# A recommendation tower on one core: index load on ScalarE's queue, tables loaded in pieces, wider product strips in quarter 0, and eight tables instead of five fetched by matmul in quarter 2

## The chip, the cores and the metric

The kernel runs on one core of one Trainium2 chip. The metric is the device time of one execution in microseconds (us); the time of a kernel is the median of its runs. TensorE is PE in the profile, VectorE is DVE, ScalarE is ACT, GpSimd is POOL and SyncE is SP. The suffix q (SPq, ACTq, PEq) is an engine's queue of instructions.

## The reference: what is computed

```
e  = stack([tbl_f[ids[:, f]] for f in range(26)], axis=1)    # [512, 26, 32]: 26 embedding rows a sample
x1 = einsum('bik,bjk,hij->bhk', e,  e, W1) + b1              # 128 maps from all pairs of fields
x2 = einsum('bik,bjk,hij->bhk', x1, e, W2) + b2              # 128 maps from (map, field)
z  = sum(concat([x1, x2], axis=1), axis=-1)                  # [512, 256]
h  = relu(concat([z, dense_ctx], axis=1) @ W_top1 + b_top1)  # 272 -> 512
h  = relu(h @ W_top2 + b_top2)                               # 512 -> 256
y  = h @ W_top3                                              # [512, 1]
```

Everything is float32. Tables have 1,000 to 125,000 rows of 32 numbers.

## The kernel before, in words

The batch of 512 is cut into four quarters (NQ = 4) of 128 samples. All engines run programs of their own that meet at semaphores; there is no planner, and the order of the work on each engine is the order in which it is written.

**Weights, once.** PE multiplies W2, field by field (26 steps `l`), with `w1_pairs`, the symmetric sums of W1 that DVE builds from `w1_sb`. ACT copies each step's 128x352 result from PSUM to `vmat` (L626), DVE folds `vmat` (`fold_v`, 71 additions on line L748 and the last two on L870), and PE transposes the folded weights (`turn_weights`, L434), ACT copying them out (L655). `fold_v` needs all 26 results; `turn_weights` waits for `v_folded`. `keep_warm` (L351) are products of the identity that nobody reads: WARM_LOADS of them at the start, WARM_LISTS before the first lists.

**Embeddings.** Most fields come by one indirect DMA each on POOL (`emb`, L323): fields in three parts, U (8 fields), V (8) and A (10). The eight small tables of SMALL can come in another way. A table of 1,000 or 1,250 rows lies in SBUF as 100 or 125 partitions of ten rows (`table_sb`, L281). DVE makes a one-hot matrix from the ids (`marks_of`, L708 to L720), PE multiplies it with the table (`candidates_of`, L346, five or eight products of 320 columns), and DVE masks the ten candidates and adds them up (`fetch`, L773, L748, L788). Quarters in WIDE take all eight tables this way ("marked"), the others the first five; the rest is gathered by POOL. For quarter 0 the ids are spread over the partitions by PE (`spread_ids`, L358, ident[0:9] against 9 rows of ids); for quarters 1 to 3 a DMA on SP repeats them (`ids_row`, L288). At step l = FETCH_AT of the weights PE turns to `candidates_of(0)`; before step l = LAY_AT, ACT turns to `lay(0, 0)`.

**Each quarter.** DVE transposes the embeddings into `emb_t` (L793: `first_group`, `second_group`, `last_group`) and forms products of pairs (L801, L827). ACT lays squares and a block diagonal into `diag` (`lay`, L581 to L585; `lay_first` lays U and V, `lay_last` A). `diag` is zeroed once, one half by ACT (two `clear`, L606) and the other by DVE (L880); its ones are set on L885. PE then runs the lists: 8 `list_one` (L421, 108 moving columns, 128 output rows in four strips of HC = 32) and 4 `list_two` (L405, 44 columns), in the order LISTS. ACT copies each out (L538, L548). SP moves the pair sums to other partitions with 13 DMAs as soon as the last `list_two` is out (L300 to L305). `z_of` multiplies `sums1` (L443) and `sums2` (L446), then waits for SP's moves and multiplies `gram` (L453 to L455). ACT's `copy_z` (L555, L557) brings z to SBUF. The tower of a quarter runs inside the next quarter's lists: `mlp_first` (L469, L470) at FIRST_AFTER, `mlp_second` (L492) at SECOND_AFTER, `mlp_third` at THIRD_AFTER.

PE's order around a quarter: `candidates_of(2)` stands after `z_of(0)` and ahead of the lists of quarter 1, `candidates_of(3)` after `z_of(1)`; `candidates_of(1)` after the lists of quarter 0, ahead of `turn_weights`. On ACT, after the lists of quarter q, come `lay_first(q+1)`, `lay_last(q+1)`, `copy_z(q)`. Two conditions that are already in the code and that a longer WIDE switches on for quarter 2:

```
if q in WIDE and q > 1:               # candidates_of
    pe.wait_ge(z2_ready, q - 1)
    pe.wait_ge(z1_ready, q - 1)
...
if q + 2 in WIDE:                     # mlp_first
    pe.wait_ge(masked_ready, until(q + 3))
```

Of the kernel before, what the change touches and what calls it, by code (L numbers as in the profile page):

```python
# [12 lines left out]
P = 128  # L13
# [87 lines left out]
def build(nc, ids, ids_of, marks, tables, dense_t, w1, w2_t, columns, w_top1, w_top2, y):  # L101
    with ExitStack() as ctx:
# [12 lines left out]
        ids_small, ids_small_f = early[0:NF, 0:P].bitcast(I32), early[0:NF, P:2 * P]  # L115
# [3 lines left out]
        ids_row = [None, *(sb(f"ids_row{q}", [NA, len(marked(q)) * P], I32) for q in range(1, NQ))]  # L119
        hot_of_quarter = [hot_first[:], *(r[:].bitcast(F32) for r in ids_row[1:])]  # L120
# [48 lines left out]
        LISTS = [(two, n - two) for n in range(T1) for two in (False, True) if not two or 1 <= n < 1 + T2]  # L169
        FIRST_AFTER, SECOND_AFTER, THIRD_AFTER = (True, 0), (True, 2), (False, 7)  # L170
# [3 lines left out]
        small_in = sem("small_in")  # L174
        small_cast = sem("small_cast")
# [92 lines left out]

        y_out = z1_bank[0:1, 3 * P:4 * P]

        @block.sync
        def _(sp):
            ids_q = ids.rearrange("(q p) f -> p q f", p=P)
            sp.dma_start(idx[:, 0], ids_q[:, 0]).then_inc(ids_in[0], 16)
# [54 lines left out]
        def _(pe):  # L329
            def candidates_of(q):  # L330

                if q == 0:
                    pe.wait_ge(tables_in, 16 * NALL)
# [23 lines left out]
            for j, f in enumerate(marked(0)):  # L357
                mm = nc.tensor.matmul(spread_ids(j), at(ident[0:NF], f - OF, (0, NA)), ids_small_f[:], start=True, stop=True)  # L358
# [176 lines left out]
        def _(act):  # L535
# [62 lines left out]
            def w2_of(c):  # L598
                ls = slice(FIRST[c], FIRST[c] + N_OF[c])
                act.dma_start(w2_sb[:, ls], w2_t[:, ls]).then_inc(w2_in[c], 16)  # L600

            act.dma_start(w1_sb[:], w1).then_inc(w1_in, 16)
            w2_of(0)

            def clear(i):
                nc.scalar.activation(at(diag[:], i * CLEAR, (1, CLEAR)), at(zero[:], 0, (0, CLEAR)), ACT.Copy).then_inc(cleared, 1)  # L606

            act.wait_ge(zero_made, 1)
            clear(0)
            w2_of(1)  # L610
# [6 lines left out]
            w2_of(2)  # L617
            clear(1)
            for l in range(F):
                if l == LAY_AT:  # L620
                    act.wait_ge(emb_turned, 1)
                    act.wait_ge(cleared, 3)
                    act.wait_ge(ones_made, 2)
                    lay(0, 0)
# [10 lines left out]
            for q in range(NQ):  # L635
# [34 lines left out]
        def _(dve):  # L670
            nc.vector.memset(zero[:], 0.0).then_inc(zero_made, 1)
            nc.vector.memset(wt1_d[:], 0.0).then_inc(padded, 1)
            nc.vector.memset(dense[:], 0.0).then_inc(padded, 1)
            dve.wait_ge(small_in, 16)
            nc.vector.tensor_copy(ids_small_f[:], ids_small[:]).then_inc(small_cast, 1)
# [23 lines left out]
            def marks_of(q):  # L699
# [18 lines left out]
                nc.vector.tensor_scalar(hot_first[:, 0:n * P], ids_row[q][:], marks_sb[0:NA, 0:1], None, ALU.is_ge).then_inc(hot_steps, 1)  # L718
                dve.wait_ge(hot_steps, q + 2)
                nc.vector.scalar_tensor_tensor(hot_of_quarter[q], ids_row[q][:], marks_sb[0:NA, 1:2], hot_first[:, 0:n * P], ALU.is_le,  # L720
                                               ALU.mult).then_inc(hot_ready, 1)

            for i in range(2):
# [224 lines left out]
```

## Time and profile before

| | |
|---|---|
| median of 3 runs | 151.21 us (151.2 to 155.47) |
| profiled execution, its own time | 150.92 us |
| its span, first to last instruction | 149.1 us |
| busy: PE, PE weight loads, POOL, DVE, ACT | 135.1, 117.3, 85.9, 91.7, 83.6 us |
| chain that ended last: PE, SP queue, DMA, ACT, issue | 60%, 14%, 10%, 10%, 4% |

The profiled execution took 150.92 us, 1.8 us of it outside the span, and lies 0.3 us under the median; all stretches below are of this execution. A float32 product shows as two instructions of the same form, so a list_one of 4 times 4 strips is 32 rows of PE.

### The profile page before, as it was taken

The numbers are of one execution on the slowest core, as the hardware profiler recorded it, in microseconds if no ns is written. First come the engines' busy times: TensorE is split into PE (matmuls) and PEld (weight loads), VectorE is DVE, ScalarE is ACT, GpSimd is POOL, SyncE is SP. The second block draws the span as 40 slices with busy tenths as digits, with TensorE's granted clock in tenths as the row PEclk, the third lists the DMA queues.
The fourth block names the chain that finished last, engine by engine and source line by source line (L and its number), as shares of the span: only waits on it lengthen the run. The fifth ranks groups of instructions, "written<-read, shape, count | busy, mean of one in ns | idle before, by whom it ended". The sixth has DMA issues, their size and how long they took to land.

```text
span 149.1 us, 5517 instructions
## 1 busy us (share of the span) xinstructions
PE 135.1 (91%) x2404; PEld 117.3 (79%) x2404; DVE 91.7 (61%) x276; ACT 83.6 (56%) x183; POOL 85.9 (58%) x87
## 2 busy tenths in 40 slices
PE   5999799799786797999999998999999899999992
PEld 5866466367685666997989898799989799989991
DVE  2698499999999998999970953757048603000000
ACT  5716407989763429596453799045489844450031
POOL 1777777777779877877777778777774000000000
PEclk9999999999999999999999999999999999999999
DMA  4994455930111411100101411100151000040000
GB/s 152 314 268 130 118 104 101 262 85 12 18 18 24 99 22 24 13 13 13 15 15 18 103 36 24 17 17 15 17 115 24 9 7 4 4 103 12 9 4 1
DMA packets 9998, 8.81 MB, mean 59 GB/s; under 512 B 3173, under 2 KB 8661, under 8 KB 9974
## 3 DMA queue, kind: packets, MB, share of 16 engines
q1 hardware_dynamic: 6806, 5.07, 13.4%
q0 software_dynamic: 2592, 1.33, 7.4%
q10 hardware_dynamic: 576, 2.05, 3.9%
q8 instruction: 19, 0.31, 0.9%
q14 instruction: 5, 0.04, 0.1%
HBM read 6.67 MB, written 0.00 MB: 45 GB/s over the span
## 4 chain that ended last, share of the span: by engine, by line
PE 60%; SPq 14%; DMA 10%; ACT 10%; issue 4%; DVE 0%
PE bank L421 15%; PE bank L346 9%; PE bank L443 8%; SPq L305 8%; DMA table_sb<-in_tbl 7%; PE bank L405 7%; PE bank L371 5%; PE bank L492 4%; ACT diag L585 4%; ACT wgt L655 3%; DMA gram<-sums_raw 2%; SPq L300 2%; PE bank L469 2%; SPq L281 2%; PE bank L470 2%
## 5 line engine op out<-in xcount | busy, mean ns | idle before, releaser
L323 POOL DMA_INDIRECT emb<-in_tbl,idx x81 | 85.2, 1051 | 27.3 <-issue 24.4
L538 ACT ACTIVATE sums<-bank 128x432 f32<-128x432 f32 x32 | 17.0, 533 | 23.1 <-PE bank L421 23.1
L443 PE MATMUL bank<-sums,wgt 128*128 128x128 f32 x208 | 24.3, 277 | 1.6 <-ACT sums L538 0.8
L443 PEld LDWEIGHTS bank<-sums,wgt 128*128 128x128 f32 x208 | 23.5, 192 | 2.8 <-ACT sums L538 1.7
L585 ACT ACTIVATE diag<-emb_t 32x256 f32<-32x256 f32 (+1 forms) x48 | 24.1, 502 | 0.4
L371 PE MATMUL bank<-w_pairs,sums 128*128 128x352 f32 x52 | 18.0, 506 | 1.1 <-ACT v_or_prod L626 1.1
L626 ACT ACTIVATE v_or_prod<-bank 128x352 f32<-128x352 f32 x26 | 11.6, 465 | 12.0 <-PE bank L371 9.9
L421 PE MATMUL bank<-diag,prod 128*32 128x108 f32 x512 | 15.0, 263 | 2.4 <-issue 1.4
L748 DVE TENSOR_TENSOR v_or_prod<-v_or_prod 128x40 f32<-128x40 f32 (+18 forms) x71 | 16.8, 324 | 0.3
L371 PEld LDWEIGHTS bank<-w_pairs,sums 128*128 128x128 f32 x52 | 10.8, 211 | 7.8 <-issue 1.7
L793 DVE STREAM_TRANSPOSE emb_t<-emb 128x256 f32<-128x256 f32 (+3 forms) x24 | 8.0, 369 | 13.0 <-DMA emb<-in_tbl,idx 13.0
L421 PEld LDWEIGHTS bank<-diag,prod 128*32 128x32 f32 x512 | 12.8, 110 | 3.4 <-issue 3.2
L421 PE MATMUL bank<-diag,v_or_prod 128*32 128x108 f32 x512 | 15.0, 262 | 0.0
L421 PEld LDWEIGHTS bank<-diag,v_or_prod 128*32 128x32 f32 x512 | 12.5, 109 | 1.0 <-issue 0.4
L912 DVE TENSOR_SCALAR h_sb<-bank,cols_sb 128x128 f32<-128x128 f32 x1 | 0.4, 351 | 21.0 <-PE bank L500 21.0
L346 PE MATMUL bank<-table_sb,ids_row 100*128 100x320 f32 (+1 forms) x30 | 8.7, 434 | 0.8 <-ACT sums L538 0.8
L801 DVE TENSOR_TENSOR prod<-emb_t 128x256 f32<-128x256 f32 (+3 forms) x26 | 9.2, 413 | 0.1
L801 DVE TENSOR_TENSOR v_or_prod<-emb_t 128x256 f32<-128x256 f32 (+3 forms) x26 | 9.1, 415 | 0.1
L548 ACT ACTIVATE sums_raw<-bank 96x352 f32<-96x352 f32 x16 | 7.4, 462 | 3.0 <-PE bank L405 1.5
L346 PEld LDWEIGHTS bank<-table_sb,ids_row 100*128 100x128 f32 (+1 forms) x30 | 5.5, 190 | 3.0 <-issue 1.1
L405 PE MATMUL bank<-diag,prod 128*32 128x44 f32 x384 | 7.1, 205 | 0.5 <-issue 0.5
L405 PEld LDWEIGHTS bank<-diag,prod 128*32 128x32 f32 x384 | 6.8, 110 | 0.7 <-issue 0.7
(99 smaller groups left out, 189.9 us busy)
## 6 DMA issues: line engine op xcount, KB each, us to landing
emb<-in_tbl,idx POOLq DMA_INDIRECT x81, 3.0
sums<-sums_raw SPq DMA_DIRECT2D x8, 160.0 KB
sums<-in_w_t ACTq DMA_DIRECT2D x2, 512.0 KB, 4.5
wt<-in_W_top SPq DMA_DIRECT2D x2, 512.0 KB, 8.6
ids_row<-in_ids_of SPq DMA_DIRECT2D x3, 312.5 KB
sums<-in_w_t ACTq DMA_DIRECT2D x1, 640.0 KB, 7.9
gram<-sums_raw SPq DMA_DIRECT2D x40, 8.0 KB
table_sb<-in_tbl SPq DMA_DIRECT2D x4, 156.2 KB
```

Of the source, the lines that this page charges most:

```text
L305: sp.dma_start(gram[r:r + NUV, int(a >= GRAM0)], sums2_raw[RAW2:ROWS2, a]).then_inc(gram_moved, 16)
L323: nc.gpsimd.indirect_dma_start(out=emb[:, q, f * K:(f + 1) * K], out_offset=None, in_=tables[ORDER[f]], in_offset=bass.IndirectOffsetOnAxi ...
L346: nc.tensor.matmul(candidates(q, j), hot_of_quarter[q][0:n, j * P:(j + 1) * P], table_sb[0:n, j], start=True, stop=True).then_inc(candidat ...
L371: nc.tensor.matmul(bank[l % 4][:, 0:NCOL], w2_sb[:, ORDER[l], :], w1_pairs[:], start=True, stop=True).then_inc(v_filled, 1)
L405: mm = nc.tensor.matmul(sum2_banks[n % 2][r:r + HC, o:o + W2], weights(q, t, col, HC), moving(q, t, A0), start=True, stop=True)
L421: mm = nc.tensor.matmul(sum1_banks[n % 3][r:r + HC, o:o + W1], weights(q, t, r, HC), moving(q, t, 0), start=True, stop=True)
L443: nc.tensor.matmul(z2_bank[:, 0:P], wgt1[:, l, :], sums1[:, l, :], start=(l == 0), stop=False)
L538: nc.scalar.activation(sums1[:, :, n * G1 * NG:(n + 1) * G1 * NG].rearrange("p l (t g) -> p l t g", g=NG), sum1_banks[n % 3][:, 0:G1 * W1] ...
L585: last = nc.scalar.activation(diag[rows, q % 2, :, l0:l0 + n, g].rearrange("p t f b -> p f t b"), fields(rows), ACT.Copy)
L626: nc.scalar.activation(at(vmat, l * NCOL, (1, NCOL)), bank[l % 4][:, 0:NCOL], ACT.Copy).then_inc(v_out, 1)
L748: return nc.vector.tensor_tensor(dst, dst, term, ALU.add)
L801: return nc.vector.tensor_tensor(at(prods[q % 2], 2 * (LIST1[c] + d * N_OF[c]), (2, n), (2 * NP, SQ // 2), (1, 2)), at(et, SLOT[c] * SQ, ( ...
```

## The change

- SP's first DMA, `idx[:, 0]` (the ids of quarter 0 that POOL's gathers need), goes to ACT's queue, ahead of `w1`. All that follows on SP comes one place earlier.
- A table of 125 partitions is loaded as two DMAs, of 112 and of 13 partitions (12 table DMAs, not 8). `ids_row` is filled on 128 partitions, not 125; quarter 2 has eight fields of it, in two DMAs.
- The W2 parts for l = 8 to 15 and l = 16 to 25 go from ACT's queue to SP's, behind the tables. ACT no longer issues between its copies.
- WARM_LOADS is 8 (was 6). `spread_ids` runs over 128 rows of ids (zeroed by DVE, 9 of them filled), not 9.
- FETCH_AT is 8 (was 10). On DVE `marks_of(0)` comes ahead of the digits of the ids (L726 to L741).
- `diag` is zeroed by ACT alone: four `clear`, the last two at l = 8. DVE's zeroing of 3456 columns goes; the ones are set in two halves, the second behind `marks_of(1)`.
- In quarter 0 `list_one` uses strips of 64 output rows, so half as many instructions.
- LISTS: `list_two(n)` follows `list_one(n)` directly, so the last `list_two` comes one `list_one` earlier; SECOND_AFTER is the place behind the last `list_two` (three, not two). `mlp_first` comes after two lists, not three.
- WIDE = (0, 2): quarter 2 too fetches eight tables by matmul. POOL has 78 gathers, not 81; `candidates_of(2)` has eight products, waits for `copy_z(0)`, and `mlp_first(0)` waits for all of their masks. ACT runs `copy_z(0)` between `lay_first(1)` and `lay_last(1)`.

```diff
-WIDE = (0,)
-WARM_LOADS, WARM_LISTS = 6, 10
+PIECES = {125: ((0, 112), (112, 125)), 100: ((0, 100),)}
+WIDE = (0,2)
+WARM_LOADS, WARM_LISTS = 8, 10
-FETCH_AT, LAY_AT = 10, 17
+FETCH_AT, LAY_AT = 8, 17
...
-        LISTS = [(two, n - two) for n in range(T1) for two in (False, True) if not two or 1 <= n < 1 + T2]
-        FIRST_AFTER, SECOND_AFTER, THIRD_AFTER = (True, 0), (True, 2), (False, 7)
+        LISTS = [(two, n) for n in range(T1) for two in (False, True) if not two or n < T2]
+        FIRST_AFTER, SECOND_AFTER, THIRD_AFTER = (True, 0), (True, 3), (False, 7)
...
-            sp.dma_start(idx[:, 0], ids_q[:, 0]).then_inc(ids_in[0], 16)
...
-                n = ROWS[f] // RP
-                sp.dma_start(table_sb[0:n, j], tables[f].rearrange("(a b) k -> a (b k)", b=RP)).then_inc(tables_in, 16)
+                rows = tables[f].rearrange("(a b) k -> a (b k)", b=RP)
+                for a, b in PIECES[ROWS[f] // RP]:
+                    sp.dma_start(table_sb[a:b, j], rows[a:b]).then_inc(tables_in, 16)
+            for c in range(1, 3):
+                sp.dma_start(w2_sb[:, w2_of(c)], w2_t[:, w2_of(c)]).then_inc(w2_in[c], 16)
...
-                                             [[0, NA], [B, n], [1, P]])).then_inc(row_in[q], 16)
+                                             [[0, P], [B, n], [1, P]])).then_inc(row_in[q], 16)
...
-                mm = nc.tensor.matmul(spread_ids(j), at(ident[0:NF], f - OF, (0, NA)), ids_small_f[:], start=True, stop=True)
+                mm = nc.tensor.matmul(spread_ids(j), at(ident[:], f - OF, (0, NA)), ids_small_f[:], start=True, stop=True)
...
+                strip = HC if q else 2 * HC
...
-                    for r in range(0, P, HC):
-                        mm = nc.tensor.matmul(sum1_banks[n % 3][r:r + HC, o:o + W1], weights(q, t, r, HC),
+                    for r in range(0, P, strip):
+                        mm = nc.tensor.matmul(sum1_banks[n % 3][r:r + strip, o:o + W1], weights(q, t, r, strip),
...
+            act.dma_start(idx[:, 0], ids_q[:, 0]).then_inc(ids_in[0], 16)
             act.dma_start(w1_sb[:], w1).then_inc(w1_in, 16)
...
             for l in range(F):
+                if l == FETCH_AT:
+                    clear(2).then_inc(cleared, 1)
+                    clear(3).then_inc(cleared, 1)
                 if l == LAY_AT:
...
                 if q + 1 < NQ:
                     lay_first(q + 1)
+                if q + 2 in WIDE:
+                    copy_z(q)
+                if q + 1 < NQ:
                     lay_last(q + 1)
-                copy_z(q)
+                if q + 2 not in WIDE:
+                    copy_z(q)
...
-            marks_of(0)
-            nc.vector.memset(diag[:, 1], 0.0).then_inc(cleared, 1)
...
+            ones_of(0)
             fetch(0)
             first_group(0)
             marks_of(1)
+            ones_of(1)
             second_group(0)
```

## Rows read from the trace of the kernel before

**Rows 1.** Chain that ended last, in order of time: start, us, what.

```profile
6.40 11.13 DMA table_sb<-in_tbl
...
43.65 0.50 issue
...
46.51 1.38 issue
...
54.28 0.45 PE bank L434 x4
...
67.43 2.70 PE bank L346 x10
...
72.51 0.42 PE bank L469 x2
72.93 0.22 PE bank L470 x2
```

**Rows 2.** PE's waits between 60 and 120 us: in total, times, longest.

```profile
PE bank L453 <- DMA gram<-sums_raw: 1.2, 2, 0.7
```

**Rows 3.** Timeline of the start: start, us, engine, line, operation, count, idle before.

```profile
1.52 2.93 PE L351 MATMUL bank<-ident 128*128 128x128 f32 x12 [1.52 <-POOL ident L315]
4.65 3.77 PE L358 MATMUL bank<-early,ident 9*125 9x128 f32 x16 [0.20 <-DVE early L675]
5.82 1.64 ACT L606 ACTIVATE diag<-zero 128x1728 f32<-128x1728 f32 x1 [0.21 <-issue]
17.58 4.58 PE L346 MATMUL bank<-table_sb,hot_first 125*128 125x320 f32 x16 [1.08 <-DMA table_sb<-in_tbl]
22.79 4.01 ACT L626 ACTIVATE v_or_prod<-bank 128x352 f32<-128x352 f32 x7 [5.80 <-PE bank L371]
26.59 1.16 POOL L323 DMA_INDIRECT emb<-in_tbl,idx  x1 [0.30 <-issue]
33.69 0.72 DVE L793 STREAM_TRANSPOSE emb_t<-emb 128x320 f32<-128x320 f32 x2
38.88 1.81 PE L421 MATMUL bank<-diag,prod 128*32 128x108 f32 x64 [1.05 <-ACT diag L585]
```

**Rows 4.** Timeline, around the turn from quarter 0 to quarter 1.

```profile
51.16 0.89 DVE L870 TENSOR_TENSOR two_fields<-v_or_prod 128x320 f32<-128x320 f32 x2
...
57.58 0.89 DVE L720 SCALAR_TENSOR_TENSOR ids_row<-ids_row,marks_sb,hot_first 125x640 f32<-125x640 int32 x1
...
58.84 0.60 DVE L793 STREAM_TRANSPOSE emb_t<-emb 128x256 f32<-128x256 f32 x2
...
61.15 0.46 ACT L581 ACTIVATE v_or_prod<-emb_t 128x256 f32<-128x256 f32 x1 [1.63 <-DVE emb_t L793]
...
66.36 0.51 ACT L582 ACTIVATE v_or_prod<-emb_t 128x320 f32<-128x320 f32 x1
...
70.06 1.79 PE L421 MATMUL bank<-diag,v_or_prod 128*32 128x108 f32 x64
```

**Rows 5.** Timeline around the start of quarter 3's lists.

```profile
112.84 1.04 POOL L323 DMA_INDIRECT emb<-in_tbl,idx  x1 [0.30 <-issue]
...
115.40 0.74 DVE L793 STREAM_TRANSPOSE emb_t<-emb 128x320 f32<-128x320 f32 x2 [0.59 <-DMA emb<-in_tbl,idx]
...
116.56 2.23 ACT L585 ACTIVATE diag<-emb_t 32x320 f32<-32x320 f32 x4
...
119.13 1.80 PE L421 MATMUL bank<-diag,v_or_prod 128*32 128x108 f32 x64
```

**Rows 6.** Busy by stretch: PE, PEld, DVE, ACT, POOL; PEclk, DMA share, GB/s.

```profile
4.00:6.00 2.00, 1.80 (x9) 1.51 (x8) 1.69 (x19) 1.19 (x5) 1.35 (x2) 1.00 1.02 379
12.00:14.00 2.00, 2.00 (x8) 1.32 (x7) 1.39 (x1) 1.35 (x3) 1.39 (x3) 1.00 0.37 114
8.35:12.00 3.65, 3.65 (x7) 2.18 (x7) 3.49 (x7) 0.93 (x2) 2.73 (x4) 1.00 0.90 258
12.00:16.50 4.50, 4.50 (x15) 2.62 (x13) 3.56 (x9) 3.25 (x7) 3.28 (x5) 1.00 0.40 123
```

More of the change, by code:

```diff
@@ L114, in build @@
         y_sb = early[0:1, :]
-        ids_small, ids_small_f = early[0:NF, 0:P].bitcast(I32), early[0:NF, P:2 * P]
+        ids_small, ids_small_f = early[0:NF, 0:P].bitcast(I32), early[:, P:2 * P]
         low_f, quot, quot_big, quot_rp = (
@@ L118, in build @@
         hot_first = sb("hot_first", [NA, NALL * P])
-        ids_row = [None, *(sb(f"ids_row{q}", [NA, len(marked(q)) * P], I32) for q in range(1, NQ))]
-        hot_of_quarter = [hot_first[:], *(r[:].bitcast(F32) for r in ids_row[1:])]
+        ids_row = [None, *(sb(f"ids_row{q}", [P, len(marked(q)) * P], I32) for q in range(1, NQ))]
+        hot_of_quarter = [hot_first[:], *(r[0:NA].bitcast(F32) for r in ids_row[1:])]
         marks_sb = sb("marks_sb", [P, 2 + RP])
@@ L174, in build @@
         small_in = sem("small_in")
+        small_cleared = sem("small_cleared")
         small_cast = sem("small_cast")
@@ L267, in spread_ids, with w2_of @@
             return bank[4 + j // 4][0:NA, j % 4 * P:(j % 4 + 1) * P]
+        def w2_of(c):
+            return slice(FIRST[c], FIRST[c] + N_OF[c])
         y_out = z1_bank[0:1, 3 * P:4 * P]
+        ids_q = ids.rearrange("(q p) f -> p q f", p=P)
         @block.sync
         def _(sp):
-            ids_q = ids.rearrange("(q p) f -> p q f", p=P)
-            sp.dma_start(idx[:, 0], ids_q[:, 0]).then_inc(ids_in[0], 16)
             sp.dma_start(ids_small[:], ids_of[:, 0:P]).then_inc(small_in, 16)
@@ L332, in candidates_of @@
                 if q == 0:
-                    pe.wait_ge(tables_in, 16 * NALL)
+                    pe.wait_ge(tables_in, 16 * sum(len(PIECES[ROWS[f] // RP]) for f in SMALL))
                 pe.wait_ge(hot_ready, q + 1)
@@ L596, in lay_last, with clear @@
                 lay(q, 2).then_inc(last_diag_ready, 1)
-            def w2_of(c):
-                ls = slice(FIRST[c], FIRST[c] + N_OF[c])
-                act.dma_start(w2_sb[:, ls], w2_t[:, ls]).then_inc(w2_in[c], 16)
+            def clear(i):
+                return nc.scalar.activation(at(diag[:], i * CLEAR, (1, CLEAR)), at(zero[:], 0, (0, CLEAR)), ACT.Copy)
+            act.dma_start(idx[:, 0], ids_q[:, 0]).then_inc(ids_in[0], 16)
             act.dma_start(w1_sb[:], w1).then_inc(w1_in, 16)
-            w2_of(0)
-            def clear(i):
-                nc.scalar.activation(at(diag[:], i * CLEAR, (1, CLEAR)), at(zero[:], 0, (0, CLEAR)), ACT.Copy).then_inc(cleared, 1)
+            act.dma_start(w2_sb[:, w2_of(0)], w2_t[:, w2_of(0)]).then_inc(w2_in[0], 16)
             act.wait_ge(zero_made, 1)
-            clear(0)
-            w2_of(1)
+            clear(0).then_inc(cleared, 1)
             act.wait_ge(w1_in, 16)
@@ L616, in _ @@
             nc.scalar.activation(w1_pairs[:, ONES:ONES + 1], b1, ACT.Copy).then_inc(squares_laid, 1)
-            w2_of(2)
-            clear(1)
+            clear(1).then_inc(cleared, 1)
             for l in range(F):
+                if l == FETCH_AT:
+                    clear(2).then_inc(cleared, 1)
+                    clear(3).then_inc(cleared, 1)
                 if l == LAY_AT:
                     act.wait_ge(emb_turned, 1)
-                    act.wait_ge(cleared, 3)
-                    act.wait_ge(ones_made, 2)
+                    act.wait_ge(cleared, 4)
+                    act.wait_ge(ones_made, 1)
                     lay(0, 0)
@@ L717, in marks_of @@
                 dve.wait_ge(candidates_filled, until(1))
[L718 removed]
+                nc.vector.tensor_scalar(hot_first[:, 0:n * P], ids_row[q][0:NA], marks_sb[0:NA, 0:1], None, ALU.is_ge).then_inc(hot_steps, 1)
                 dve.wait_ge(hot_steps, q + 2)
[L720 removed]
+                nc.vector.scalar_tensor_tensor(hot_of_quarter[q], ids_row[q][0:NA], marks_sb[0:NA, 1:2], hot_first[:, 0:n * P], ALU.is_le,
                                                ALU.mult).then_inc(hot_ready, 1)
+            marks_of(0)
             for i in range(2):
@@ L877, in fold_v, with ones_of @@
                 last.then_inc(v_folded, 1)
-            marks_of(0)
-            nc.vector.memset(diag[:, 1], 0.0).then_inc(cleared, 1)
-            nc.vector.memset(at(prods[0], 2 * ONES, (2 * NP, SQ // 2), (1, 2)), 1.0)
-            dve.wait_ge(cleared, 3)
-            for i in range(2):
+            def ones_of(i):
+                dve.wait_ge(cleared, 2 * i + 2)
                 for g in range(NG):
```

6 lines of the change are left out of this document (5 added, 1 removed).

## The prediction, made before the changed kernel ran

> **What bounds the kernel now.** I read the chain that ended last first, since PE is busy 91% of the span and the question is where it is not. From 67.43 on the chain is almost all PE; what breaks it is a short wait for SP's moves of `gram` in quarters 1 and 2 [rows 1, 2]. Before that the chain runs over three other things: the table load that lands 11.1 us after its last issue and lets `candidates_of(0)` start at 17.58 [rows 1, 3]; ACT, which from 22.79 copies weight results and lays quarter 0 without a pause until the lists start at 38.88 [rows 3]; and, inside the lists of quarter 0, two stretches of 0.50 and 1.38 us in which PE waits for nothing shown [rows 1]. Then I read the timeline for the engines beside that chain. DVE runs from the candidates of quarter 0 through `fold_v` to 52.05 and on to 58.47 with next to no wait [rows 4], so it is a second chain of nearly the same length. POOL is a third: its last gather is issued at 112.84, quarter 3 is laid at 118.79 (116.56 + 2.23), and its lists start at 119.13 [rows 5]. Whatever brings PE forward by more than 0.4 us must bring POOL's gathers forward as well.
>
> **The start, to the lists of quarter 0.** Call C the start of `candidates_of(0)`, 17.58 now. It needs three things.
>
> (a) The tables. While they alone are under way, at 12 to 14 us, the DMA share is 0.37 and 114 GB/s flow, against 1.02 and 379 GB/s at 4 to 6 us [rows 6]: about six of 16 engines carry them. Pieces of 112 partitions should use all. Bytes up to the last table: w1 338 KB, one W2 part 512 KB, tables 1,125 KB, 2.0 MB; at 300 GB/s (a value between 258 and 379 [rows 6]) 6.6 us from about 2.5. Twelve issues in place of eight end near 7.6 on SP (eight take 3.85 us, from 2.5 on). With 3 to 4.5 us from issue to landing, as w1 and the first W2 part had, the tables are there at 10.7 to 12.1; I take 11.5, since (b) ends later anyway. If the pieces do nothing it stays 17.5. The Trainium skill, in "DMA: Bandwidth & Descriptors" (Why a DMA increments its semaphore by 16 and not by 1), says that a DMA uses the largest number of engines up to 16 that divides its slowest dimension, so 5 for 125 partitions, 10 for 100, 16 for 112. The share of 0.37 agrees with 5 to 10 engines; by the page the load on the fullest engine falls from 179 KB of tables to 92 KB, which would put the landing near 10.
>
> (b) The first eight weight products. The seven rows of 8.35 to 12.00 are 0.52 us each and the 15 of the next 4.50 us 0.30 [rows 6]. The identity products at the start show the slow pace too: 12 in 2.93 us [rows 3], where the tower's later take 0.22 for two [rows 1]. The granted clock reads 1.00 throughout, but the spacing is that of the 1.2 GHz level until 12.0 and of 2.4 GHz after. Ahead of the rise stood 3.65 us of 128-row products; ahead of these, 3.77 us of 9-row products had left it low. Now 16 identity rows (3.9 us at 0.244) end at 5.4, and the spread follows over 128 rows. At the high level from there on, the spread takes 16 x 0.12 = 1.9 us, the weights start at 7.3 and eight of them (0.585 each, two rows) end at 12.0. With the trace's own behaviour, the spread takes 3.8 us again, the weights start at 9.2 and run their first stretch at the low pace as in 8.35 to 12.00, and the eighth ends at 15.7. A rise within the spread lies between, at some 13. I take the near end, since the added rows are of the form that stood ahead of the rise.
>
> (c) The marks: DVE starts them with the spread's end and takes 3.0 us, to 10.4 (12.2 in the cold case). The digits follow on DVE (1.5 us) and are ready before the first candidate.
>
> So C = 12.3, bounds 12.0 to 15.7, and 17.6 if the tables do not move. W2's second and third part land after the tables; they are needed at C + 4.6 and eight products later, which covers them. POOL's ids are issued at the same time as before, one queue over, so the gathers keep their times. w1 is issued 0.42 us later, covered by the spread. The two `clear` at l = 8 cost ACT 3.3 us [rows 3] inside its 5.8 us of idle; DVE's 2.94 us of zeroing goes from a stretch that waited for the tables anyway: both nothing.
>
> ACT after C: before, from C to the lists 21.3 us (38.88 - 17.58). Two more copies stand in it, 2 x 0.57, so 22.5: lists at 34.8, 4.1 earlier. DVE after C: 16.1 us to the transpose of the A fields (33.69 [rows 3]), plus 0.5 for the ones: 28.9. But the last gather of quarter 0 is issued at 26.59 [rows 3] and a gather lands some 2.5 us later (112.84 to 115.40 [rows 5]), so 29.2, not 33.69: 4.5 earlier.
>
> **Quarter 0's lists.** Half of the `list_one` instructions go. The two unexplained stretches, 1.88 us, lie where PE runs most instructions in a microsecond; the same lists broken up by the tower's products in later quarters have 0.35 at most. I take them for the fetch of instructions and let them go whole (bounds 0 to 1.9). The work itself: four strips of 32 take 0.84 us for 32 rows, and one stream of 108 columns at the pace of the 128-column products costs two rows of 0.1 for each of 4 t, 0.80; so no change, bounds -0.3 to +0.9 us in the quarter. Against it: a change of form costs, 0.42 us for the first pair of `mlp_first` against 0.22 [rows 1], so 0.1 to 0.2 each, eight times: 1.0, where strips of one width may have changed for nothing. "TensorEngine Tiling (Array Packing)" of the Trainium skill (Key Properties) states that a change of tiling mode drains TensorE; the 0.42 agrees. By that rule the wide strips cost here; without it the end of `candidates_of(1)` would be 1.0 earlier. Sum: 15.4 us from the lists to `turn_weights` at 54.28 become 14.5, so 49.3.
>
> DVE: from the A transpose to the end of `fold_v` 18.36 us (33.69 to 52.05), so 47.6: PE, at 49.3, is the later one. PE's turn to z1 takes 13.15 us (54.28 to 67.43 [rows 1]): z1 at 62.4. DVE goes on with `fetch(1)` and `marks_of(2)`, 6.42 us to 58.47 [rows 4], with eight fields in place of five +0.86 (1.43 x 3/5): 54.9. ACT starts `lay_first(1)` 2.3 us behind that (58.84 to 61.15) and takes 5.2 (to 66.36): 62.4 [rows 4].
>
> **The turn to quarter 1.** Here the change adds a wait. Behind it on PE are the eight candidates and all lists of quarter 1; on ACT `lay_last(1)` is queued behind `copy_z(0)`. Both z and `lay_first` end at 62.4, the two copies take 0.7, candidates start at 63.1, against 67.43. Eight take 2.63 x 8/5 = 4.2, not 2.63: lists at 67.4, against 70.06 [rows 4]. `lay_last(1)`, 2.7 us from 63.1, is hidden by the 4.2 of candidates, and so is DVE's mask work; `mlp_first(0)` waits for masks that are 0.5 us behind PE's last candidate, while two lists of 1.5 us lie between. Head start left: 2.7 us of 4.1 to 5.3; 1.6 went to three more candidates, 0.7 to the wait.
>
> **Quarters 1 to 3.** The last `list_two` is out earlier by one `list_one` (0.85) and by `mlp_second` (2.0): 2.85 us, more than the waits for `gram`, 1.2 us in two quarters [rows 2], which vanish; PE is next late. Quarter 3 has no such wait. POOL: three gathers less, 3 x 1.25 = 3.75 us. The floor for quarter 3's lists is 118.8 - 3.75 = 115.0; PE comes at 119.13 - 2.7 - 1.2 = 115.3. So the eight tables are needed for the gain, and the two limits end together.
>
> Sum: 2.7 + 1.2 = 3.9 us, less 0.2 for the near-tie in quarter 3: 3.7. The profiled 150.92 becomes 147.2; on the median of 151.21, 147.5 (-2.4%).
>
> **Rivals.**
>
> *The clock rises late or not at all with the spread* (C = 15.7). While DVE's chain leads, the lists of quarter 1 start at C + 54.8, here 70.5, 0.4 later than now; with 1.2 from `gram`, 150.4. For it: the rise came only behind the weights' own products. Against: the rows of the spread are now of 128 partitions, like those ahead of the rise.
>
> *The stretches without a cause stay, or wide strips are slower.* PE reaches `turn_weights` up to 2 us later; z1 at 64.4, lists at 69.4: 149.5.
>
> *The new turn eats more than it is given* (slower). Price: 1.6 us for three candidates, 0.7 for the wait, 0.9 for longer marks, before `lay_first(1)`. It decides from C = 16.4 on, where the lists start at 71.2 and the 1.2 of `gram` is used up. If table landing does not move, C = 17.6, lists 72.4, and the time 152.4. For it: the ids, W2 and twelve tables now share SP's queue. Against: the low DMA share while tables are late.
>
> *More than I count*: PE is early enough that only the gathers hold quarter 3, lists at 115.0 or, with gathers that run faster, 114.5: 146.7.
>
> **Chances.** Forecast 0.5 (146.9 to 148.3), late clock 0.17, slow strips or stretches 0.13, the turn 0.12, more gain 0.08. Under 2% nothing here can be told from no change; the line is at 148.2. Faster by over 2%: most of 0.5 and the 0.08, 0.53. Within: 0.42. Slower by over 2%, above 154.2, needs the turn and slow strips together: 0.05. The range goes from 146.4 to 151.2, which leaves out the turn's rival and little else.
>
> **What would show it.** Weight products at 0.3 us a row from about 7.3; candidates of quarter 0 at 12 to 13 with the wait for tables gone; A transpose of quarter 0 at 29.2, waiting for a gather; lists at about 34.8, 67.4 and 115.3; no stretch over 0.5 us without a cause in quarter 0; no wait of PE for `gram`; in front of `candidates_of(2)` a wait of about 0.7 us for ACT. Wrong it would be if DVE's fold started no earlier, if strips of 64 took over 0.9 us a list, or if quarter 3 still waited for gathers.

## The result

The changed kernel takes 148.16 us (median of 4 runs, 147.85 to 148.49), the kernel before, run beside it, 151.31. The ratio is 0.976, 95% interval 0.972 to 0.980: faster by 2.4%. This ratio, and those below, are the estimate on record and need not equal the quotient of the two medians, which is 0.979 here. Forecast were 147.5 us and a factor of 0.976: the ratio is met, the median lies 0.7 us above the forecast and inside its range of 146.4 to 151.2.

The profiled execution took 147.85 us with a span of 146.1, against 150.92 and 149.1: 3.07 us, where the forecast had 3.7. Where they came from, read at the places that the prediction named:

| place | before | forecast | after |
|---|---|---|---|
| C, start of `candidates_of(0)` | 17.58 | 12.3 | 12.56 |
| lists of quarter 0 | 38.88 | 34.8 | 35.05 |
| `turn_weights`, first product | 54.1 | 49.3 | 48.99 |
| lists of quarter 1 | 70.06 | 67.4 | 67.30 |
| lists of quarter 3 | 119.13 | 115.3 | 115.51 |
| from there to the end of the span | 29.97 | 29.97 | 30.59 |

The start of the changed kernel answers to [rows 3]. Timeline: start, us, engine, line, operation, count, idle before.

```profile
1.52 3.62 PE L360 MATMUL bank<-ident 128*128 128x128 f32 x16 [1.52 <-POOL ident L324]
2.71 1.10 POOL L332 DMA_INDIRECT emb<-in_tbl,idx  x1 [1.24 <-DMA idx<-in_ids]
4.97 1.91 PE L367 MATMUL bank<-early,ident 128*125 128x128 f32 x16
6.72 4.90 PE L380 MATMUL bank<-w_pairs,sums 128*128 128x352 f32 x16
12.02 3.16 ACT L611 ACTIVATE diag<-zero 128x1728 f32<-128x1728 f32 x2
12.56 4.58 PE L355 MATMUL bank<-table_sb,hot_first 125*128 125x320 f32 x16 [0.94 <-DMA sums<-in_w_t]
22.00 0.64 DVE L810 STREAM_TRANSPOSE emb_t<-emb 128x256 f32<-128x256 f32 x2 [1.08 <-DMA emb<-in_tbl,idx]
30.38 0.73 DVE L810 STREAM_TRANSPOSE emb_t<-emb 128x320 f32<-128x320 f32 x2
35.05 1.01 PE L432 MATMUL bank<-diag,prod 128*64 128x108 f32 x16 [1.06 <-ACT diag L596]
```

The spread takes 1.91 us in place of 3.77, eight weight products 4.9 in 16 rows (0.31 a row), and PE's wait ahead of the candidates names W2 (`sums<-in_w_t`), not the tables. The two clears lie in ScalarE's idle. The turn to quarter 1 answers to [rows 4]:

```profile
47.51 0.88 DVE L887 TENSOR_TENSOR two_fields<-v_or_prod 128x320 f32<-128x320 f32 x2
56.91 0.46 ACT L592 ACTIVATE v_or_prod<-emb_t 128x256 f32<-128x256 f32 x1 [2.51 <-DVE emb_t L810]
61.92 0.39 PE L466 MATMUL bank<-sums,wgt 128*128 128x128 f32 x2
62.40 0.27 ACT L568 ACTIVATE z_sb<-bank 128x128 f32<-128x128 f32 x1
62.81 4.55 PE L355 MATMUL bank<-table_sb,ids_row 125*128 125x320 f32 x16 [0.50 <-ACT z_sb L568]
67.30 0.76 PEld L432 LDWEIGHTS bank<-diag,v_or_prod 128*32 128x32 f32 x32 [0.44 <-issue]
```

The wait for `copy_z(0)` is there and costs PE 0.50 us; ScalarE's `lay_first(1)` and PE's z end within 0.3 us of each other, the tie that was forecast. PE's waits from 60 us on answer to [rows 2]:

```profile
PE bank L454 <- ACT sums L549: 0.8, 3, 0.4
PE bank L414 <- issue: 0.8, 1, 0.8
PE bank L432 <- issue: 0.7, 1, 0.7
PE bank L355 <- ACT z_sb L568: 0.5, 1, 0.5
```

No wait for `gram` is left, but two stretches in which PE waits for nothing shown have come up, of 0.68 us in quarter 1 and 0.78 in quarter 3. The second, at 124.16, lies in the last row of the table and is why that is 0.62 longer than before; the kernel before has no such stretch there. Quarter 3 answers to [rows 5]:

```profile
108.69 1.04 POOL L332 DMA_INDIRECT emb<-in_tbl,idx  x1 [0.30 <-issue]
111.18 0.74 DVE L810 STREAM_TRANSPOSE emb_t<-emb 128x320 f32<-128x320 f32 x2 [0.20 <-DMA emb<-in_tbl,idx]
113.17 2.20 ACT L596 ACTIVATE diag<-emb_t 32x320 f32<-32x320 f32 x4
115.51 1.00 PE L432 MATMUL bank<-diag,v_or_prod 128*32 128x108 f32 x32
```

ScalarE lays until 115.37, PE's z ends near 115.4 and the lists start at once: a tie of laying and PE. The gathers are 0.8 us behind it. In the five experiments in which PE waited for this laying behind a gather (1, 2, 8, 11 and 12), the lists start 3.50 to 3.53 us after the transpose; here 111.18 + 3.5 would be 114.7, against 115.51.

### The profile page after: what moved, and what is told of

Same layout as the page of the kernel before. It is cut to its first block, busy times and chain, and to the rows that moved or that the text cites. A ratio compares the mean times of both kernels' runs of the same rounds, so it can differ in the third digit from the quotient of the medians.

```text
span 146.1 us, 5295 instructions
## 1 busy us (share of the span) xinstructions
PE 134.0 (92%) x2286; PEld 116.4 (80%) x2286; DVE 91.2 (62%) x280; ACT 85.7 (59%) x185; POOL 84.2 (58%) x84
## 4 chain that ended last, share of the span: by engine, by line
PE 53%; DVE 23%; DMA 8%; ACT 5%; POOL 5%; issue 4%; DVEq 0%
PE bank L432 15%; PE bank L454 12%; DVE v_or_prod L765 9%; DMA emb<-in_tbl,idx 7%; PE bank L414 6%; PE bank L355 5%; POOL emb L332 5%; PE bank L503 4%; DVE prod L818 3%; ACT diag L596 2%; PE bank L457 2%; PE bank L480 2%; DVE emb_t L810 2%; PE bank L481 2%; DVE prod L844 2%
## 5 line engine op out<-in xcount | busy, mean ns | idle before, releaser
L332 POOL DMA_INDIRECT emb<-in_tbl,idx x78 | 83.6, 1071 | 24.7 <-issue 23.5
L380 PE MATMUL bank<-w_pairs,sums 128*128 128x352 f32 x52 | 16.0, 461 | 1.1 <-ACT v_or_prod L635 1.1
L432 PE MATMUL bank<-diag,v_or_prod 128*32 128x108 f32 x512 | 15.7, 263 | 0.8 <-issue 0.7
L432 PE MATMUL bank<-diag,prod 128*32 128x108 f32 (+1 forms) x384 | 14.9, 263 | 1.1 <-ACT diag L596 1.1
L810 DVE STREAM_TRANSPOSE emb_t<-emb 128x256 f32<-128x256 f32 (+3 forms) x24 | 8.0, 371 | 11.5 <-DMA emb<-in_tbl,idx 11.5
L380 PEld LDWEIGHTS bank<-w_pairs,sums 128*128 128x128 f32 x52 | 9.7, 190 | 6.7 <-ACT v_or_prod L635 1.7
L635 ACT ACTIVATE v_or_prod<-bank 128x352 f32<-128x352 f32 x26 | 11.6, 465 | 5.6 <-PE bank L380 3.2
L432 PEld LDWEIGHTS bank<-diag,prod 128*32 128x32 f32 (+1 forms) x384 | 12.6, 119 | 2.1 <-issue 1.7
L355 PE MATMUL bank<-table_sb,ids_row 100*128 100x320 f32 (+1 forms) x36 | 10.4, 436 | 1.3 <-ACT sums L549 0.8
L355 PEld LDWEIGHTS bank<-table_sb,ids_row 100*128 100x128 f32 (+1 forms) x36 | 6.6, 189 | 4.1 <-issue 1.7
L790 DVE TENSOR_TENSOR v_or_prod<-bank,mask 128x320 f32<-128x320 f32 x13 | 6.3, 491 | 4.8 <-PE bank L355 4.4
L414 PE MATMUL bank<-diag,v_or_prod 128*32 128x44 f32 x384 | 7.2, 204 | 0.8 <-issue 0.8
```

The lines of the kernel that those rows point to most:

```text
L332: nc.gpsimd.indirect_dma_start(out=emb[:, q, f * K:(f + 1) * K], out_offset=None, in_=tables[ORDER[f]], in_offset=bass.IndirectOffsetOnAxi ...
L355: nc.tensor.matmul(candidates(q, j), hot_of_quarter[q][0:n, j * P:(j + 1) * P], table_sb[0:n, j], start=True, stop=True).then_inc(candidat ...
L380: nc.tensor.matmul(bank[l % 4][:, 0:NCOL], w2_sb[:, ORDER[l], :], w1_pairs[:], start=True, stop=True).then_inc(v_filled, 1)
L414: mm = nc.tensor.matmul(sum2_banks[n % 2][r:r + HC, o:o + W2], weights(q, t, col, HC), moving(q, t, A0), start=True, stop=True)
L432: mm = nc.tensor.matmul(sum1_banks[n % 3][r:r + strip, o:o + W1], weights(q, t, r, strip), moving(q, t, 0), start=True, stop=True)
L635: nc.scalar.activation(at(vmat, l * NCOL, (1, NCOL)), bank[l % 4][:, 0:NCOL], ACT.Copy).then_inc(v_out, 1)
```

## The experiments

All edits are on the changed kernel. Ratios are to the kernel before on the same chip; its median was 151.4 in experiments 1 to 4, 151.7 in 5 to 8 and 153.2 in 9 to 12, so times are compared by ratio or by the profiled execution. With four executions of most kernels the intervals are wide, and in most cases it is the profiled execution that decides between two theories.

**1. Strips of 32 in quarter 0.**

```diff
-                strip = HC if q else 2 * HC
+                strip = HC
```

> The changed kernel with strips of 32 in quarter 0 too (256 rows of list_one in place of 128 twice). Theory A (the stretches without a cause are late blocks of PE's instructions, every 256 of them): stretches of 0.5 to 1.4 us come back inside quarter 0's lists, about 2 us in sum, while a pair of list_one and list_two falls from 1.74 to 1.49 us (four pairs, 1.0 us); the turn to the folded weights moves from 48.7 to about 49.7, the lists of quarter 1 from 67.3 to about 68.1, the time to 148.7 (ratio to before 0.981). Rival B (the stretches had another cause and went for another reason): no stretch, PE 1.0 us earlier, then held by DVE and ScalarE, which end their part at the same moment as PE now: 148.1 (0.976).

Measured: 148.86 us, ratio 0.981 (0.967 to 0.995), span 146.9. PE's waits for nothing in quarter 0:

```profile
39.83 0.43 PE L414 MATMUL bank<-diag,prod 128*32 128x44 f32 x16 [0.32 <-issue]
43.83 2.80 PE L432 MATMUL bank<-diag,prod 128*32 128x108 f32 x99 [1.29 <-issue]
```

The profile decides for theory A; the interval covers the 0.976 of rival B as well. Two stretches, 1.6 us, are back, and the candidates of quarter 2 start at 64.08 and not 62.81. (At quarter 3's lists another 0.62 us is a wait for laying, behind a last gather issued at 110.64 and not 108.69.) How many instructions stand ahead of each stretch tells the cause. The windows from 0 to the middle of a stretch count, in brackets, the instructions of PE and PEld up to there (the two columns behind the length); first the kernel before, then the changed one, then this experiment:

```profile
0.00:43.90 43.90, 38.68 (x348) 28.36 (x349) 36.11 (x121) 27.47 (x56) 31.23 (x36) 1.00 0.52 134
0.00:47.00 47.00, 41.03 (x476) 30.58 (x477) 39.11 (x131) 29.25 (x59) 33.91 (x38) 1.00 0.49 126
```

```profile
0.00:75.00 75.00, 67.47 (x855) 54.00 (x856) 66.91 (x216) 49.26 (x100) 57.75 (x57) 1.00 0.36 93
0.00:123.90 123.90, 114.84 (x2002) 98.32 (x2003) 90.83 (x279) 79.72 (x169) 84.24 (x84) 1.00 0.28 68
```

```profile
0.00:39.70 39.70, 35.14 (x349) 26.29 (x349) 33.45 (x121) 30.11 (x57) 29.80 (x32) 1.00 0.57 152
0.00:43.70 43.70, 37.85 (x477) 28.76 (x477) 37.34 (x137) 31.61 (x60) 33.33 (x34) 1.00 0.53 140
```

697 and 953 instructions before, 698 and 954 here: 256 apart, at the same count in two different programs, and in the changed kernel 1711 is 1014 further on than 697, and 4005 is 2294 further on than 1711: four and nine times some 255. Counted like this, 29 of the 32 stretches without a cause in the profiles of all fourteen kernels stand a whole multiple of 255 behind 697, to within ten instructions. Experiments 3, 4 and 5 have theirs after the same 1711 and 4005 as the changed kernel, in 3 some 8 us later. The other three, one of 0.16 us in experiment 6 and two of 0.36 us ahead of `turn_weights` in 8 and 11, stay open.

So PE's instructions come in blocks of 256. The page of the changed kernel's profile lists 18 transfers of an instruction queue, 0.29 MB, so 16 KB each, and its 4572 products and weight loads are 17.9 times 256; before there were 19 and 4808 (18.8). A stretch is then the wait for a block that lists used up faster than it came: in the kernel before PE ran the 256 instructions from 44.16 on in 2.34 us and went on 3.72 us after that start, in this experiment 2.71 and 4.00 us. The Trainium skill, in "Runtime: NRT & Kernel Launch" (Instruction fetch mechanics), gives blocks of 256 instructions too, and says that crossing one is mostly hidden. Here the traces differ where strips stand close: crossing took up to 1.38 us. Most other crossings show nothing.

**2. Five tables in quarter 2.**

```diff
-WIDE = (0,2)
+WIDE = (0,)
```

> WIDE = (0,): quarter 2 fetches five tables again, 81 gathers, copy_z(0) back behind lay_last(1), no wait ahead of candidates_of(2). Theory A (GpSimd's gathers are a floor for quarter 3): last gather issued 3 x 1.25 later than 108.7, so 112.4, lists of quarter 3 at about 118.2 in place of 115.5, although quarter 1 starts its lists some 2 us earlier: 150.8 (ratio 0.996). Rival B (gathers have slack; the three products, 1.6 us, and the wait, 0.5, are a pure cost): 146.0 (0.966).

Measured: 150.88 us, ratio 0.990 (0.985 to 0.995), span 148.3. PE ends its work for quarter 2 early and then waits for quarter 3 to be laid:

```profile
114.35 0.74 DVE L810 STREAM_TRANSPOSE emb_t<-emb 128x320 f32<-128x320 f32 x2 [1.50 <-DMA emb<-in_tbl,idx]
117.86 1.01 PE L432 MATMUL bank<-diag,v_or_prod 128*32 128x108 f32 x32 [2.29 <-ACT diag L596]
```

The line says diag, but the transpose ahead of it waited for a gather, the last of 81, issued at 111.89. Theory A, with the lists of quarter 3 at 117.86 where 118.2 was forecast; the time came out better than its 0.996 and far from rival B's 0.966. Three more products, 1.6 us of candidates in quarter 1, buy 2.35 us in quarter 3.

**3. Tables in one piece.**

```diff
-PIECES = {125: ((0, 112), (112, 125)), 100: ((0, 100),)}
+PIECES = {125: ((0, 125),), 100: ((0, 100),)}
```

> Tables of 125 partitions in one DMA each, as before; all else of the change stays. Theory A (pieces bring the tables 5 us earlier and the start of candidates_of(0), C, decides): C at about 17.0 instead of 12.6, DVE no longer waits 1.1 us for the U gathers, lists of quarter 1 at about 70.7 instead of 67.3: 151.3 (ratio 1.000). Rival B (W2 leaving the way of the tables did it, not the pieces): C stays under 13.5, 148.3 (0.979).

Measured: 155.46 us, ratio 1.020 (1.005 to 1.035), span 154.5: dearer than either theory, and slower than the kernel before. C came at 18.39 (17.0 expected). What ended last there was not a table but the second part of W2, which stands behind the tables in SP's queue; it was issued at 6.55 and landed 11.8 us later. Then:

```profile
18.39 7.56 PE L355 MATMUL bank<-table_sb,hot_first 125*128 125x320 f32 x16 [5.53 <-DMA sums<-in_w_t]
12.50:18.30 5.80, 0.36 (x2) 0.00 (x0) 0.61 (x7) 3.80 (x4) 4.28 (x6) 0.94 0.99 238
18.40:25.40 7.00, 7.00 (x15) 4.60 (x16) 2.94 (x6) 0.00 (x0) 5.30 (x6) 0.57 0.96 257
```

After 5.5 us without a product the granted clock (the third number from the end) is 0.57 of full, the 1.2 GHz level for nearly all of the stretch, and the candidates take 7.56 us in place of 4.58. The kernel before waited there for 1.1 us alone, since it did ten weight products first, the first seven rows of them at the pace of the low level; a faster start needs the faster tables, or it pays twice.

**4 and 5. The spread over nine rows; and with six warm loads as well.**

```diff
-                mm = nc.tensor.matmul(spread_ids(j), at(ident[:], f - OF, (0, NA)), ids_small_f[:], start=True, stop=True)
+                mm = nc.tensor.matmul(spread_ids(j), at(ident[0:NF], f - OF, (0, NA)), ids_small_f[0:NF], start=True, stop=True)
-WARM_LOADS, WARM_LISTS = 8, 10       # the second kernel only
+WARM_LOADS, WARM_LISTS = 6, 10
```

> The spread over 9 rows of ids again, with 8 warm loads kept; all else of the change stays. Theory A (nine-row products leave TensorE at 1.2 GHz): spread 3.8 us, weight products at 0.58 us a row for some 3.6 us, C at about 15.5 instead of 12.6, of which the U gathers' wait hides 1.1: lists of quarter 1 at 69.1, 149.9 (ratio 0.990). Rival B (two more identity products are what lifted the clock): 2.4 GHz from about 5 us on, C 12.6, 148.1 (0.976).

> Spread over nine rows and six warm loads, both as before; all else of the change stays. The nine-row kernel of the last series gave a broad set of times (148.7 to 152.6) with one profile in which the clock had risen at 5 us. Theory A (nine rows leave the clock low, and eight loads lift it only in some executions): with six it stays low as before, weight products at 0.58 us a row until about 12, C at 15.5, 150.5 to 151 (ratio 0.995). Rival B (the spread of nine rows is not what matters): 148.2 to 148.6.

Measured: 151.01 us (148.66 to 152.57 in 10 runs), ratio 0.993 (0.985 to 1.000), and 150.33 us (148.47 to 151.5), 0.992 (0.986 to 0.997). The profiled execution of the first is one in which the clock had risen after the identity products, and C is 13.57, of which 1.68 us are the wait for W2; in the second it had not:

```profile
1.52 3.43 PE L360 MATMUL bank<-ident 128*128 128x128 f32 x16 [1.52 <-POOL ident L324]
4.88 2.01 PE L367 MATMUL bank<-early,ident 9*125 9x128 f32 x16
```

```profile
1.52 2.93 PE L360 MATMUL bank<-ident 128*128 128x128 f32 x12 [1.52 <-POOL ident L324]
4.38 3.77 PE L367 MATMUL bank<-early,ident 9*125 9x128 f32 x16
8.08 8.00 PE L380 MATMUL bank<-w_pairs,sums 128*128 128x352 f32 x16
15.92 4.49 PE L355 MATMUL bank<-table_sb,hot_first 125*128 125x320 f32 x16
```

So the profile of the first speaks for rival B and its times for theory A. For the second, theory A holds: C at 15.92 (15.5 expected) and a ratio of 0.992 whose interval has A's 0.995 in it and not B's times. By the ratios, 128 rows in the spread are worth some 2.5 us in the median; in the best executions (148.66 and 148.47) much less. Between the two kernels no difference can be told, and what lifted the clock in one execution and not in another is not shown.

**6. Tables in one piece, but TensorE kept busy.**

```diff
# and PIECES as in 3
             for l in range(F):
+                if l == FETCH_AT:
+                    keep_warm(20, 7)
```

> Tables whole as in the run before, but TensorE fills its wait ahead of candidates_of(0) with 20 identity products (about 4.7 us). Theory A (of the 7.3 us that whole tables cost, 3.0 are the low clock after 5.5 us of idle: candidates took 7.56 us in place of 4.58): C stays near 18.4, candidates take 4.6 us, the time is 152.5 (ratio 1.003). Rival B (the low clock is an effect of the execution, not of the wait): 155.5.

Measured: 153.22 us, ratio 1.019 (1.006 to 1.031), span 151.0.

```profile
11.82 4.63 PE L360 MATMUL bank<-ident 128*128 128x128 f32 x40
16.95 4.58 PE L355 MATMUL bank<-table_sb,hot_first 125*128 125x320 f32 x16 [0.51 <-DMA sums<-in_w_t]
```

The candidates are back at 4.58 us with nothing else changed: their 3.0 us in experiment 3 were the clock. It is not the luck of one execution: the granted clock over the whole span was 0.976 to 0.978 in all four executions of experiment 3 and 1.00 in all four here. The span is 3.5 shorter, with 1.4 of it from data that came at 16.95. By ratio the two kernels can't be told apart, though their medians are 2.2 us apart, and both are dearer than expected (1.003 here).

**7. Candidates ahead of W2's wait.**

```diff
-                for c in range(3): ...wait for w2_in[c]...
                 if l == FETCH_AT:
                     candidates_of(0)
+                for c in range(3): ...wait for w2_in[c]...
```

> The changed kernel with candidates_of(0) ahead of the wait for W2's second part at l = 8, so that only tables and marks hold C. Theory A (that wait sets C at 12.56, but DVE waits for the U gathers until 22.0 behind it and ScalarE ends its part at the same time): C at 11.6 to 12.0, the lists of quarter 0 still at about 35.0: no change, 148.1 (ratio 0.976 to 0.978). Rival B (everything behind C moves with C): 147.3 (0.972).

Measured: 147.71 us, ratio 0.979 (0.968 to 0.990), span 145.8. No difference to the changed kernel can be told, and the interval covers both theories. In the profiled execution the spread took 3.13 us and not 1.91, the eighth product ended at 12.8 and C is 12.79 (11.6 to 12.0 expected), so what the edit was to show is not shown there. It does show that C is then free of any wait for data.

**C decides one for one.** Over the kernels whose quarter 2 is wide and whose lists of quarter 0 are those of the changed kernel, the start of `candidates_of(2)` follows C:

| kernel | C | `candidates_of(2)` | difference |
|---|---|---|---|
| changed | 12.56 | 62.81 | 50.25 |
| 7 | 12.79 | 62.91 | 50.12 |
| 4 (nine rows) | 13.57 | 63.81 | 50.24 |
| 5 (nine rows, six loads) | 15.92 | 66.07 | 50.15 |
| 6 (kept busy) | 16.95 | 67.24 | 50.29 |
| 3 (in one piece) | 18.39 | 71.61 | 53.22 |

50.2 us over a range of 4.4, and 3.0 more where the clock had fallen. Experiments 9 and 10, whose order of lists differs, have 50.29 and 50.63; experiment 1, with its two stretches, has 51.44. The forecast's C + 54.8 for the lists, less 4.2 for eight candidates, is C + 50.6.

**8 to 12. The order of the lists, and attempts at more.**

```diff
# 9: the order of before
+        LISTS = [(two, n - two) for n in range(T1) for two in (False, True) if not two or 1 <= n < 1 + T2]
# 9, 10 and 8: mlp_second one list_two earlier
+        FIRST_AFTER, SECOND_AFTER, THIRD_AFTER = (True, 0), (True, 2), (False, 7)
# 8, 11, 12: candidates ahead of W2's wait as in 7, the tower's weights late, quarter 0's lists two and two
+            sp.wait_ge(emb_turned, 3)
             sp.dma_start(wt1[:], ...)
+        LISTS_OF = lambda q: LISTS if q else [(t, n) for n0 in (0, 2) for t in (False, True) for n in (n0, n0 + 1)] + [(False, n) for n in range(4, T1)]
# 12
+                strip = HC if q and n < 4 else 2 * HC
```

> Four edits on the changed kernel: candidates_of(0) ahead of W2's wait; the tower's weights loaded only when quarter 0 is transposed, so that they do not delay the U gathers; quarter 0's lists two and two (four changes of strip width, not eight); mlp_second one place earlier again. Theory A: C 11.7, DVE without its wait of 1.1 us, turn to the folded weights 1.1 earlier, lists of quarter 1 at 66.0 in place of 67.3, the stretches of 0.68 and 0.78 us in quarters 1 and 3 mostly gone, gathers holding quarter 3's lists at 114.7 or later: 146.6 (ratio 0.968). Rival B (the blocks of instructions come late wherever lists stand close, and the moves of gram are needed again): no more than 0.5 gained, 147.7.

> The order of lists and of the tower's products as before (LISTS, SECOND_AFTER), all else of the change stays. Theory A (the new order took away 1.2 us of waits for gram in quarters 1 and 2 and gave back 1.1 us of late instruction blocks in quarters 1 and 3): waits for gram of 0.5 and 0.7 us are back, stretches without a cause at most 0.4, time 148.3 (ratio 0.979). Rival B (the stretches are there in either order): 149.3 (0.986).

> New LISTS, but mlp_second behind the third list_two instead of the last. Theory A (late blocks need some 4.5 us of lists on end; mlp_second in the middle lets the fetch catch up): stretches of 0.7 us in quarters 1 and 3 gone, the moves of gram 2.0 us later, which uses their slack of 2 us up to a wait of 0.3: 147.1 (ratio 0.971). Rival B (as the combined kernel showed a wait of 1.20 for gram in quarter 1, the waits come back whole): 148.1 (0.977).

> Three edits on the changed kernel: candidates_of(0) ahead of W2's wait, the tower's weights loaded late, quarter 0's lists two and two; mlp_second stays behind the last list_two. Theory A (quarter 3 is held by gathers and ScalarE, so only 0.8 of what PE gains counts): lists of quarter 3 at 114.7 to 114.9 in place of 115.5, 147.3 (ratio 0.972). Rival B (everything behind C moves with it): 146.5 (0.966).

> The three edits, and strips of 64 for the last four list_one of quarters 1 to 3 too (fewer instructions in all, 192 matmul rows less, none of them in the dense stretch before mlp_second). Theory A (what counts is how close the instructions stand in the 4 us before a block's end): the stretches stay, moved to other places, no gain over the same kernel without it (ratio 0.972). Rival B (what counts is the number of instructions): one stretch of 0.7 us less, 146.6 (0.967).

| kernel | median us | ratio (95%) | span |
|---|---|---|---|
| 8, all | 146.73 | 0.966 (0.955 to 0.977) | 145.6 |
| 9, order of before | 149.25 | 0.983 (0.972 to 0.994) | 145.8 |
| 10, `mlp_second` earlier | 147.65 | 0.969 (0.957 to 0.982) | 145.8 |
| 11, three edits | 148.02 | 0.976 (0.964 to 0.987) | 144.4 |
| 12, three edits, wide late lists | 147.57 | 0.965 (0.949 to 0.981) | 145.6 |

In experiments 9 and 10 the waits for `gram` stand where the stretches were (PE's waits from 60 us on, first 9, then 10):

```profile
PE bank L464 <- DMA gram<-sums_raw: 1.2, 2, 0.9
PE bank L414 <- issue: 0.3, 1, 0.3
PE bank L519 <- issue: 0.2, 1, 0.2
```

```profile
PE bank L464 <- DMA gram<-sums_raw: 0.8, 1, 0.8
```

Experiment 9 keeps 0.5 us of stretches. So the new order took away 1.2 us of waits for `gram` and added 1.0 us of stretches (1.46 against 0.48), as theory A of 9 has it; the spans of 9 and of the changed kernel, 145.8 and 146.1, say the same, the ratios can't tell. Experiment 10 lost both stretches and took one wait of 0.8 (0.3 was expected); its interval covers the changed kernel's and both theories.

Experiment 8 lost the stretches of quarters 1 and 3 and got a wait for `gram` of 1.20 back. Its C was 12.82 (11.7 expected), its lists of quarter 1 came at 67.00 (66.0), and PE waited 0.77 us for the laying of quarter 3, behind a gather. Experiment 11 reached quarter 3's lists at 114.03, waiting 0.33 us for the laying, earlier than the 114.7 to 114.9 of its theory A, since its last gather was issued at 108.03; its ratio is no better than the changed kernel's, its span is 1.7 shorter. In 12 the last gather was issued at 109.08, and PE, earlier than in the changed kernel by 1.2 us at the lists of quarter 1, waited 1.33 us for the laying of quarter 3: an earlier PE gains nothing there when the gathers are late.

In 12 three stretches are left (0.41, 0.34 and 0.73, against 0.29, 0.36 and 0.59 in 11, which has a fourth of 0.36 ahead of `turn_weights`), all three at multiples of some 255 instructions. This does not decide between its two theories. Up to quarter 3 the edit takes away exactly 256 instructions (3748 stand ahead of the stretch there, 4004 in 11), so the block ends at the same product in both; and in quarter 1 nothing is changed ahead of the stretch. That the stretch stays at this product is what blocks of 256 ask for.

No kernel is shown to beat the changed one; 8, with the lowest times and no stretch in quarters 1 to 3, is the best candidate, and its interval overlaps.

## Why the prediction was right

**The sum.** 3.62 us at quarter 3's lists against 3.8 forecast, and then one step that failed: after the start of quarter 3's lists nothing was to change, and 0.62 us were lost.

**The tables.** Right in size: without pieces C is 18.4, with them 12.6. But in experiment 3 it is W2, behind the tables in the same queue, that PE waited for, so the run shows what pieces do for the whole queue and not when whole tables land. When tables in pieces land is seen once, in experiment 12, where 11.5 had been forecast:

```profile
11.86 4.58 PE L357 MATMUL bank<-table_sb,hot_first 125*128 125x320 f32 x16 [0.28 <-DMA table_sb<-in_tbl]
```

The move of W2 behind the tables and the earlier FETCH_AT were not tested alone.

**The clock.** Right in the end taken, and in part luck: the same 16 products of the spread took 1.91, 2.15, 2.7 and 3.1 us in different executions of kernels with the same start, so the near end was one of several. The forecast's 7.3 for the first weight product was 6.72 in this execution: the spread started at 4.97, where 5.4 was forecast, and the weights 1.75 us later.

**"They are needed at C + 4.6."** Wrong. Step l = 8 is the first of W2's second part, and its wait stands in the code ahead of `candidates_of(0)`. It held PE for 0.94 us and made C 12.56, where the products had ended at 11.6. C was met by two errors that offset each other: products 0.4 us earlier than the 12.0 forecast, and a wait that was not in the sum.

**"The gathers keep their times."** Wrong at the start: the ids on ScalarE's queue landed 1.69 us after issue, the first gather was issued at 2.71 and not 4.34. Of these 1.6 us 0.4 were left at the last gather, issued at 108.69: 4.15 us earlier, 3.75 of them for three gathers. But the eighth gather, issued at 11.60, landed at 21.97 (DVE's wait of 1.08), which made the A transpose 30.38 and not 29.2; it did not wait for a gather, as the forecast had it. The 1.08 us cost nothing: experiments 4 and 9, without the wait, start `candidates_of(2)` at C + 50.24 and C + 50.29, the changed kernel at C + 50.25, because PE came to `turn_weights` at 48.99, 0.6 us after DVE's last fold; with 1.49 us of it, in experiment 10, it is C + 50.63. Only two more of the kernels show that wait, of 0.2 and 1.5 us; what makes it was not settled.

**Strips.** Equal without neighbours: the last four lists take 3.36 us with strips of 64 (quarter 0) and 3.38 with strips of 32 (quarter 3). The change of width costs what was forecast, and the rows show it bare (after, then with strips of 32):

```profile
36.79 1.00 PE L432 MATMUL bank<-diag,prod 128*64 128x108 f32 x16
37.73 0.87 PE L414 MATMUL bank<-diag,prod 128*32 128x44 f32 x48
38.53 1.01 PE L432 MATMUL bank<-diag,prod 128*64 128x108 f32 x16
```

```profile
36.66 0.99 PE L432 MATMUL bank<-diag,prod 128*32 128x108 f32 x30
38.14 0.97 PE L432 MATMUL bank<-diag,prod 128*32 128x108 f32 x30
```

A pair of `list_one` and `list_two` takes 1.74 us with 64 and 1.48 with 32, 0.13 for each change of width; two and two in quarter 0 brought `candidates_of(2)` to C + 49.7 in three kernels, 0.5 less, as half the changes should. This agrees with what the Trainium skill, in "TensorEngine Tiling (Array Packing)" (Key Properties), states, that a change of tiling mode drains TensorE. From the lists of quarter 0 to `turn_weights` it was 13.94 us, where 14.5 had been forecast.

**"I let them go whole."** Right for quarter 0 and the mis-sized term of the sum: 2.23 us of late blocks before (0.50, 1.38, 0.35), 1.46 after (0.68, 0.78). The new order puts six lists on end between `mlp_first` and `mlp_second` where four had been, so the blocks are late there; with four again (experiments 9 and 10) 0.5 us and nothing are left. The forecast had the cause and used it in quarter 0 alone.

**The turn, `gram` and the gathers.** Right, each within 0.3 us: the wait 0.50 (0.7), lists at 67.30 (67.4), no wait for `gram`, and experiment 2 shows the floor that the gathers set in quarter 3. In the changed kernel itself it lies at 114.7, 0.3 us below the forecast's 115.0.

## What to carry to other kernels

Count the instructions of a dense stretch of small products as a load of their own: where PE waits for nothing, count its instructions up to there, and if the gaps lie multiples of about 255 recorded ones apart, suspect the fetch of instructions. Two remedies worked here: half the instructions in the dense stretch itself (experiment 1 took that away and the stretches came back), and long products in the middle of it (experiment 10). When two or three engines end a stage together, a step on one of them buys only up to the next; read the floor of each (here ScalarE's laying, and 0.8 us behind it POOL's last gather) before taking work away, and accept work on the leading engine if it lowers the floor. In front of each wait that is moved, read what the same step waits for besides.

## What was not expected of the hardware

- 5.5 us without a product dropped the granted clock to 0.57 in the next 7 us and made 4.58 us of products 7.56; 20 identity products in the gap, 4.63 us, kept it at 1.00.
- PE's blocks of 256 instructions came late by 0.2 to 1.4 us where lists of strips stood on end, 29 of 32 stretches at multiples of some 255 recorded instructions.
- The ids as ScalarE's first DMA landed in 1.69 us, and the gathers that wait for them started 1.63 us earlier than when they were SP's first. The queue need not be the reason: `early`, on SP in both kernels, was there by 2.26 in place of 4.31 too, and `w1` (338 KB), issued beside the ids before, came 0.41 us behind them. No run tells the two apart.
